# Attention scores as two row tiles of 64 partitions that write two PSUM banks

### What does this kernel compute?

```python
def _interact(x, wq, wv, wr):           # x: (samples, 39, 64), H = 8 heads of D = 8
    q = einsum('bfe,oe->bfo', x, wq).reshape(b, f, H, d)
    v = einsum('bfe,oe->bfo', x, wv).reshape(b, f, H, d)
    scores = einsum('bihd,bjhd->bhij', q, q) / d ** 0.5
    attn = softmax(scores, axis=-1)
    out = einsum('bhij,bjhd->bihd', attn, v).reshape(b, f, e)
    return relu(out + einsum('bfe,oe->bfo', x, wr))
# att_dnn: 39*64 -> 1024 -> 512 -> 256 -> 1, dnn the same on the input, sigmoid of the sum
```

### What does the change do?

A part's score matmul becomes two, each over 64 partitions (two quads, 78 columns), which write to two neighbouring banks. One bank then holds two quads of six parts where it held four quads of three. The two banks of a pair are filled together ahead of both shifts, and wait together for the exponentials that free them. The buffer of the queries, `q_heads`, shrinks from four quads deep to two. Shapes and number of the maxima, diagonals, shifts and exponentials stay.

```diff
-        q_heads = [sb(f"q_heads{s}", [P, QUADS, HALVES, HF]) for s in range(Q_RING)]
+        q_heads = [sb(f"q_heads{s}", [P, PAIRED, HALVES, HF]) for s in range(Q_RING)]
@@ read_q
-                sp.dma_start(q_heads[ring][32 * q:32 * q + 32, q, :, :].rearrange("p hf x -> p (hf x)"), heads[q]) \
+                sp.dma_start(q_heads[ring][32 * q:32 * q + 32, q % PAIRED, :, :].rearrange("p hf x -> p (hf x)"),
+                             heads[q]) \
@@ sync
-                            sp.wait_ge(s_done, -(-start(j - Q_RING + 1) // HALF))
+                            sp.wait_ge(s_done, 2 * -(-start(j - Q_RING + 1) // FILL))
@@ tensor (HALF = 3, FILL = 6, PAIRED = 2, HC = 4 * 39, PC = 2 * 39)
                 def scores(b):
-                    if b >= RING:
-                        pe.wait_ge(exp_done, b - RING + 1)
-                    for j in range(HALF):
+                    if b + 1 >= RING:
+                        pe.wait_ge(exp_done, b + 2 - RING)
+                    for j in range(FILL):
                         u, g, hf = part_of(HALF * b + j)
                         if g == 0 and hf == 0:
                             pe.wait_ge(q_in[u % 2], Q_IN * (u // 2 + 1))
-                        last = nc.tensor.matmul(psS[0:T, b % RING, j * HC:(j + 1) * HC],
-                                                q_bd[u % Q_RING][:, hf, g].rearrange("p s f -> p (s f)"),
-                                                q_heads[u % Q_RING][:, :, hf, g * F:(g + 1) * F],
-                                                start=(j == 0), stop=False, skip_group_check=True)
-                    last.then_inc(s_done, 1)
+                        for i in range(2):
+                            rows = slice(64 * i, 64 * i + 64)
+                            last = nc.tensor.matmul(psS[0:T, (b + i) % RING, j * PC:(j + 1) * PC],
+                                                    q_bd[u % Q_RING][rows, hf, g].rearrange("p s f -> p (s f)"),
+                                                    q_heads[u % Q_RING][rows, :, hf, g * F:(g + 1) * F],
+                                                    start=(j == 0), stop=False, skip_group_check=True)
+                            if j == FILL - 1:
+                                last.then_inc(s_done, 1)
@@ the loop over pairs of banks
                         scores(b)
                     if 2 <= b < banks + 2:
                         shift(b - 2)
-                    if 0 <= b and b + 1 < banks:
-                        scores(b + 1)
-                    if 2 <= b and b - 1 < banks:
                         shift(b - 1)
                     due = range(mixed_before[b], mixed_before[b + 2])
                     if due:
-                        pe.wait_ge(exp_done, due[-1] // HALF + 1)
+                        pe.wait_ge(exp_done, 2 * (due[-1] // FILL + 1))
@@ mixing
-                                e_sb[:, k // HALF % E_RING, k % HALF * QUADS + q, :], start=True, stop=True)
+                                e_sb[:, (k // FILL * 2 + q // PAIRED) % E_RING, k % FILL * PAIRED + q % PAIRED, :],
+                                start=True, stop=True)
@@ scalar
-                            act.wait_ge(mix_done, HALF * (k - E_RING + 1))
+                            act.wait_ge(mix_done, FILL * ((k - E_RING) // 2 + 1))
```

More of the change, by code:

```diff
@@ L130, in attention_stage @@
     HC = QUADS * F
+    PC = QUADS // 2 * F
     SCALE = float(D) ** -0.5
@@ L138, in attention_stage @@
     HEADS = HALF * QUADS
+    PAIRED = QUADS // 2
+    FILL = 2 * HALF
     PARTS = HALVES * GROUPS
@@ L404, in attention_stage @@
         banks = parts // HALF
-        assert banks * HALF == parts
+        assert banks * HALF == parts and banks % 2 == 0
         steps = -(-start(slots) // (2 * HALF)) * 2
```

### Where does the old version spend its time?

One profiled execution on the slowest core, in us unless ns is written; L12 is line 12 of the kernel. 1 busy time (PEld: TensorE's weight loads), 2 busy tenths in 40 slices (PEclk: granted clock), 3 DMA queues, 4 the chain that ended last, 5 costly groups with the idle time before them and its releaser, 6 DMA issues. The chain is left out here.

```text
span 605.8 us, 16985 instructions; the slowest of 8 cores (591.0 to 605.8 us)
## 1 busy us (share of the span) xinstructions
PE 507.6 (84%) x6988; PEld 445.4 (74%) x6988; DVE 392.1 (65%) x535; ACT 356.0 (59%) x594; POOL 251.9 (42%) x244
## 2 busy tenths in 40 slices
PE   0478888779778999798989999993869997899997
PEld 0377667668666888687878888882768997799995
DVE  4545666766846878567877777765957868444440
ACT  2434555566665777567766878765734449444443
POOL 5445667566535666456657575763000000000000
PEclk9998988999987999979989999998798999899999
DMA  6464555456464544784535353530099588394000
GB/s 125 74 130 101 114 119 115 107 126 117 104 116 91 101 113 92 176 184 89 120 78 122 95 125 88 122 71 18 7 305 350 129 166 288 114 356 140 0 1 1
DMA packets 89542, 74.08 MB, mean 122 GB/s; under 512 B 62855, under 2 KB 79880, under 8 KB 87224
## 3 DMA queue, kind: packets, MB, share of 16 engines
q1 hardware_dynamic: 79736, 62.79, 42.5%
q10 hardware_dynamic: 7968, 8.39, 4.9%
q0 software_dynamic: 1760, 1.81, 2.1%
HBM read 47.96 MB, written 8.07 MB: 92 GB/s over the span
## 5 line engine op out<-in xcount | busy, mean ns | idle before, releaser
L336 POOL TENSOR_TENSOR m_diag<-m,minus_diag 117x468 fp32r<-117x468 f32 x152 | 163.3, 1084 | 138.2 <-DVE m L649 137.6
L539 PE MATMUL psS<-q_heads,q_bd 128*117 128x156 f32 x1032 | 180.1, 311 | 17.2 <-DMA q_heads<-q_rows 8.3
L539 PEld LDWEIGHTS psS<-q_heads,q_bd 128*117 128x117 f32 x1032 | 158.2, 188 | 27.9 <-ACT e_sb L707 10.5
L649 DVE TENSOR_REDUCE m<-psS 117x12 f32<-117x468 f32 x172 | 106.6, 625 | 80.5 <-PE psS L539 72.8
L970 PE MATMUL ps<-xT,w_part 128*128 128x256 f32 x960 | 126.9, 293 | 17.6 <-DVE w_part L897 15.4
L970 PEld LDWEIGHTS ps<-xT,w_part 128*128 128x128 f32 x960 | 121.5, 198 | 23.2 <-DVE w_part L897 16.1
L707 ACT ACTIVATE e_sb<-psS 117x468 f32<-117x468 f32 x172 | 91.7, 563 | 58.0 <-PE psS L548 35.1
L548 PE MATMUL psS<-m_diag,ones_block 117*117 117x468 f32 x172 | 85.5, 497 | 15.4 <-POOL m_diag L336 14.9
L893 ACT ACTIVATE w_part<-w_ring 128x1280 fp32r<-128x1280 f32 x32 | 40.7, 1271 | 62.7 <-PE ps L970 55.5
L897 DVE TENSOR_TENSOR w_part<-w_ring,w_part 128x1280 fp32r<-128x1280 f32 x32 | 47.7, 1490 | 45.4 <-ACT w_part L893 45.1
L357 ACT ACTIVATE v_sb<-psP,is_sample 117x512 f32<-117x512 f32 x99 | 60.8, 685 | 24.9 <-PE psP L297 24.4
(11 more groups left out here) (63 smaller groups left out, 402.6 us busy)
## 6 DMA issues: line engine op xcount, KB each, us to landing
q_heads<-q_rows SPq DMA_DIRECT2D x132, 78.0 KB
w_ring<-in_dnn_w SPq DMA_DIRECT2D x8, 1280.0 KB, 11.9
w_ring<-in_att_w SPq DMA_DIRECT2D x8, 1280.0 KB, 13.9
q_rows<-qr ACTq DMA_DIRECT2D x66, 117.0 KB
q_bd<-q_rows SPq DMA_DIRECT2D x99, 78.0 KB
o_dense<-o_back SPq DMA_DIRECT2D x186, 39.0 KB
w_ring<-x SPq DMA_DIRECT2D x19, 117.0 KB
wide<-x SPq DMA_DIRECT2D x19, 117.0 KB
```

Of the source, the lines that this page charges most:

```text
L336: engine.tensor_tensor(m_diag[:, b % RING], m[:, b % RING, :].unsqueeze(2).to_broadcast([T, HEADS, F]), minus_diag[0:T, :].unsqueeze(1).to ...
L539: last = nc.tensor.matmul(psS[0:T, b % RING, j * HC:(j + 1) * HC], q_bd[u % Q_RING][:, hf, g].rearrange("p s f -> p (s f)"), q_heads[u % Q ...
L649: nc.vector.tensor_reduce(m[:, b % RING, :], psS[0:T, b % RING, 0:HALF * HC].rearrange("p (h f) -> p h f", h=HEADS), AX_X, ALU.max).then_i ...
```

### How fast was the old version?

| what | us |
|---|---|
| median of 3 runs | 605.55 |
| profiled execution, its time | 607.67 |
| its span, slowest core (core 4) | 605.8 |
| spans of the 8 cores | 591.0 to 605.8 |
| TensorE busy | 507.6 (84%) |
| VectorE busy | 392.1 (65%) |
| ScalarE busy | 356.0 (59%) |
| GpSimd busy | 251.9 (42%) |

### What happened to the run time?

New time over old: 1.092, so slower.

The changed kernel takes 662.87 us (median of 10 runs, 654.34 to 669.80) against 605.33 us (10 runs of the kernel before beside it). The ratio is 1.092, 95% interval 1.0849 to 1.0991: slower by about 58 us, where 588 us was forecast.

A forecast was written before the change was run, and what follows sets the result against it. TensorE was taken to nearly set the attention's pace: 43 us freed, less up to 22 us for tiling changes, left 20 to 30 us, of which 17 arrive. 605.5 - 17 = 588.5 us, 8 in 10 between 565 and 611.

The forecast's parts named there:

- a pair of row-tile passes of 78 columns takes 65 to 85 ns: Attention scores on TensorE: a pair of 78-column passes replaces one 117 ns pass, freeing 43 us over 1032 passes.
- parts of the array work at once: TensorE: array tiles overlap, read from the mixing matmuls, where four passes of 39 columns take some 44 ns.
- one more change of tiling per pair of banks costs up to 22 us: TensorE in the attention: switching tilings costs up to 0.26 us, 86 times, up to 22 us.
- the second bank queues behind the first and the scores wait for two exponentials: Attention: the second bank's maximum and diagonal queue, scores wait for two exponentials; part of the gain lost, no separate size.
- the transfers which SyncE issues allow at most 1.9 us of gain: Attention units: SyncE issues 8.2 us of transfers per 10.1 us unit, capping the gain at 1.9 us a unit.
- The rival on record: Attention scores: row tiles do not overlap, a pair costs 150 ns, 34 us more, about 650 us; slower by over 1%: 0.18.

### Why was the prediction wrong?

**The main cause.** The kernel, which now makes its attention scores by passes over 64 partitions instead of 128, went from 605.3 to 662.9 us chiefly because TensorE's granted clock fell, from 0.95 to 0.97 of full over a core's span to 0.84 to 0.90, with whole stretches at half speed (1.2 instead of 2.4 GHz; from 219.8 to 229.6 us on the profiled core, for one). It fell with the thinner passes: with the row tiles, their order and their waits kept, but 156 instead of 78 columns moved in each pass, the clock was 0.96 to 0.97 and the kernel took 639.9 us, 17 to 23 us less for more work. That the columns matter is shown by this run. How much of the 58 us is the clock's is an estimate: in stretches of full clock the changed kernel needs 1.96 to 2.03 us for each of the 172 fillings of a PSUM bank and the kernel before 1.90, which is 10 to 22 us, and the rest, 36 to 48 us, is the clock's. The 10 to 22 us fit the 27 us that the new waits for two banks at a time cost by themselves, less 9 to 17 us that the row tiles give back.

**That a pair of row-tile passes of 78 columns takes 65 to 85 ns instead of the 117 of a whole pass, and so frees 43 us.** This step failed: the pair took 115 ns, 1.38 us for twelve, and freed nothing. The step let the time of a pass follow the moving columns. At full clock 24 passes of 64 partitions held TensorE 1.38 us, just the two times 0.69 us of the twelve whole passes before. With 39 moving columns instead of 78 they took 1.35 us, with 78 weight columns instead of 117 1.00 us. The load of the 117 weight columns sets the pass, about 0.10 us, and halving the rows or the moving columns does not shorten it (a single load is recorded with 179 ns over 64 partitions and 180 over 128, medians). The step was drawn from the mixing matmuls, which move 39 columns but also load only 32 weight columns; by these runs it is the 32 that make them quick, though no run varied them. The Trainium skill's page "TensorE: Matmul & The Clock Gate", section "LDWEIGHTS (loading the stationary operand)", says that a load goes by its columns, not by the contraction rows, and gives columns / 1.2 ns; for 117 columns that makes 98 ns, an estimate from that page. The trace agrees, with 103 ns for each whole-array pass of 78 moving columns.

**That parts of the array work at once.** Right. A pair of row-tile passes took 0.10 us where two whole-array passes of as many columns took 0.21. But the row tiles need twice as many loads, and side by side they only make up for that.

**That one more change of tiling per pair of banks costs up to 22 us.** Right in kind. Blocks of 12 and 24 row-tile passes take 0.78 and 1.38 us, which leaves 0.17 us fixed per block, 15 us over 86 pairs; that this is the change of tiling is inferred. A kernel with one 64-partition matmul put ahead of each bank went from 634.0 to 703.4 us at a clock of 0.94: four such changes and two small matmuls per pair of banks cost 0.8 us. The Trainium skill's page "TensorEngine Tiling (Array Packing)", section "Key Properties", states that a change of tiling mode drains the engine; the trace agrees, with 1.01 us for six passes ahead of a change and 0.79 us without.

**That the second bank queues behind the first and the scores wait for two exponentials, counted as part of a gain that would not arrive.** The mechanism is right and much too small in the sum, which put 3 to 13 us on it (20 to 30 us left, 17 of them gained). With whole matmuls, making the scores of both banks first cost nothing that could be measured (609.6 against 607.4 us). Waiting for and handing on both banks together on top of it made 634.0 us, 27 us more than the kernel before, at an unchanged clock of 0.96. TensorE's wait for exponentials grew from 7.0 to 25.3 us and that for the diagonals from 14.9 to 24.1. In the changed kernel the row tiles give back a part of this: against that whole-matmul kernel, whose 12 passes take 1.50 to 1.61 us, they save 0.1 to 0.2 us a pair of banks, 9 to 17 us.

**That the transfers which SyncE issues allow at most 1.9 us of gain for each of the 33 units (a chunk of samples in a layer).** It stays untested, since nothing became faster.

**What was not in the sum.** The clock. The prediction put its change at nothing, without a reason, and it is the largest term of all, 36 to 48 us by the estimate above. The forecast had failed without it too, as the waits alone leave 10 to 22 us of loss. The profile before has a clock of 0.95 to 0.97 with whole passes of 156 columns and TensorE 84% busy, and no stretch from which the price of thinner passes could be read. The rival on record, row tiles that do not overlap, had the right side (650 us) by a mechanism that the runs refute: a pair took 0.10 us, two whole passes of as many columns 0.21. Its terms as they stand, 605.5 + 34 + 22, make 662 us and not 650; that this is the measured time is coincidence.

What stays open: whether the rows, the columns or the work done per time count for the clock. Whole-array passes of 78 columns got 0.906 to 0.935, between the row tiles with 78 (0.84 to 0.90) and with 156 (0.96 to 0.97). And changes of tiling alone left it at 0.94, but with the same row-tile passes more changes went with a lower clock.

### What carries over to other kernels?

Before splitting a matmul into tiles, find what sets the time of a pass. Here halving the moving columns left it alone and fewer weight columns shortened it, so the weight load set it, and the row tiles, which doubled the loads, won nothing. Packing that makes TensorE's passes thinner can cost its clock even where it is as busy as ever (84% before, 83% after), so read the granted clock of every variant beside the time. And of two buffers that are filled together, each waits for the later one's release and is handed on with the later one: with four banks in the ring, that cost 24 to 27 us.

### What was new about the hardware?

- The clock can stay low while TensorE has no idle time in the records. In the variant that filled the row tiles in two halves the passes stood back to back at half speed for 20 us (core 1; busy times of PE, PEld, DVE, ACT, POOL, clock, DMA share, GB/s):

```profile
196.00:216.00 20.00, 20.00 (x245) 15.56 (x246) 9.69 (x13) 9.40 (x17) 6.50 (x8) 0.50 0.40 83
```

The timeline in that stretch:

```profile
211.07 0.74 PE L556 MATMUL psS<-m_diag,ones_block 117*117 117x468 f32 x1
211.74 1.47 PE L546 MATMUL psS<-q_heads,q_bd 64*117 64x78 f32 x12
213.13 0.74 PE L556 MATMUL psS<-m_diag,ones_block 117*117 117x468 f32 x1
```

Twelve passes take 1.39 us here and 0.78 at full clock. That variant, with the same row-tile passes and more changes of tiling, had the lowest clock of all, 0.772 to 0.821, and took 721.5 us, though TensorE was 88% busy. Why it fell further there than in the changed kernel is not settled.

- A float32 pass on the whole array with 117 weight columns took 0.103 us with 78 moving columns (24 in 2.48 us) and 0.125 to 0.134 with 156 (12 in 1.50 to 1.61 us): twice the columns for 21 to 30% more time.
